# Moving q and k of the next image into the attention, two copies to ScalarE, and MLP matmuls into the output chain of a fused block

### Which function is being tuned?

```python
# after the convolution, y is (32, 784, 96)
y = y + gelu((layernorm(y) * g2 + b2) @ w_fc1 + b_fc1) @ w_fc2 + b_fc2   # 96 -> 384 -> 96
n = layernorm(y)
q, k, v = (n @ W[h] for W in (Wq, Wk, Wv))                # 6 heads of 16
p = softmax(causal(q @ k.T / sqrt(16)))
t = y + (p @ v) @ Wp.T + bp
u = layernorm(t)
g = softmax(u @ gate_w + gate_b), kept for the top 2 of 4 experts, renormalised
out = t + sum_e g[e] * (gelu(u @ w1[e] + b1[e]) @ w2[e] + b2[e])
```

### What was edited?

q and k of image Q are made at steps 18 to 29 of A's attention, in the two banks of the normalisations; the first normalisation of L moves to later steps. v of Q goes to banks 3 and 2, right after the attention, and its copy and that of the residual `t_sb` move from VectorE to ScalarE. In the output chain, three fc1 matmuls (first half) of the next image stand as filling between the steps. The first half of the maxima is turned after score tile 22 into bank 5, the second half after the last tile into bank 4, without the wait for the mixing of the experts. The turning of the gates is put after the second expert's input matmuls. The same statements in the lead-in before the loop, which are moved likewise, are left out here.

```diff
     side = lambda t: ps[0:C, 6 + t, 0:NS[t]]
-    q_bank = lambda t: ps[0:C, t, 0:NS[t]]
-    k_bank = lambda t: ps[0:C, 2 + t, 0:NS[t]]
+    q_bank = k_bank = side
     GATE_BANKS = (6, 7, 4, 5)
     SMAX_FROM = 6
-    TURN_AT = 5 * 6 + 1
...
     PE_SIDE = {0: ("mean", ln2, 0), 1: ("mean", ln2, 1), 9: ("var", ln2, 0), 10: ("var", ln2, 1),
-               22: ("mean", ln1, 0), 23: ("mean", ln1, 1), 31: ("var", ln1, 0), 32: ("var", ln1, 1), 46: ("back", None, 0)}
+               18: ("q", None, 0), 19: ("q", None, 1), 24: ("k", None, 0), 25: ("k", None, 1),
+               30: ("mean", ln1, 0), 31: ("mean", ln1, 1), 39: ("var", ln1, 0), 40: ("var", ln1, 1), 51: ("back", None, 0)}
     DVE_SIDE = {1: ("centre", ln2, 0), 2: ("centre", ln2, 1), 12: ("refine", ln2, 0), 14: ("refine", ln2, 1),
-                23: ("centre", ln1, 0), 24: ("centre", ln1, 1), 34: ("refine", ln1, 0), 37: ("refine", ln1, 1), 48: ("normalise", None, 0)}
-    ACT_SIDE = {13: ("guess", ln2, 0), 14: ("guess", ln2, 1), 34: ("guess", ln1, 0), 35: ("guess", ln1, 1),
-                40: ("affine", ln1, 0), 42: ("affine", ln1, 1)}
+                22: ("q", None, 0), 23: ("q", None, 1), 28: ("k", None, 0), 29: ("k", None, 1),
+                31: ("centre", ln1, 0), 32: ("centre", ln1, 1), 44: ("refine", ln1, 0), 47: ("refine", ln1, 1), 54: ("normalise", None, 0)}
+    ACT_SIDE = {13: ("guess", ln2, 0), 14: ("guess", ln2, 1), 22: ("q", None, 0), 23: ("q", None, 1), 28: ("k", None, 0), 29: ("k", None, 1),
+                43: ("guess", ln1, 0), 44: ("guess", ln1, 1), 49: ("affine", ln1, 0), 51: ("affine", ln1, 1)}
+    V_BANKS = (3, 2)
+    TURN_BANKS = (PV_BANKS[1], PV_BANKS[0])
+    TURN_AFTER = HALF_TILES + 1
+    BANK_BACK = TURN_AFTER + 4
...
+            def v_copy(m, hh):
+                lo, w = HALVES[hh]
+                rows = slice(HEADS * (lo // TT), HEADS * ((lo + w) // TT))
+                act.wait_ge(v_ps_done, m.at(2, hh + 1))
+                nc.scalar.activation(v[:, rows, 0:HD], ps[0:TT, V_BANKS[hh], 0:C * (w // TT)].rearrange("p (r d) -> p r d", d=HD), ACT.Copy).then_inc(v_done, 1)
+            def keep_t(m):
+                nc.scalar.activation(t_prev[:, :], t_sb[:, :], ACT.Copy).then_inc(t_kept, 1)
...
                         affine(L, t)
+                    elif step == "q" and has(k, 2):
+                        if t == 0:
+                            act.wait_ge(q_stored, A.at(16 * PARTS, 16 * PARTS))
+                        q_hi(Q, t)
+                    elif step == "k" and has(k, 2):
+                        if t == 0:
+                            act.wait_ge(k_stored, A.at(16 * PARTS, 16 * PARTS))
+                        k_hi(Q, t)
+                if has(k, 2):
+                    for hh in range(2):
+                        v_copy(Q, hh)
                 for t, (lo, w) in enumerate(HALVES):
...
                 if has(k, 2):
-                    act.wait_ge(q_stored, A.at(16 * PARTS, 16 * PARTS))
-                    for t in range(2):
-                        q_hi(Q, t)
+                    act.wait_ge(t2_done, A.at(2, 2))
+                    keep_t(Q)
                 for t in range(2):
                     ln_square_step(nc, act, ln3, t, NS[t], A.at(2, 0))
-                if has(k, 2):
-                    act.wait_ge(k_stored, A.at(16 * PARTS, 16 * PARTS))
-                    for t in range(2):
-                        k_hi(Q, t)
                 for t in range(2):
...
-            def fc1_half(m, hh):
+            def fc1_part(m, hh, f):
                 lo, w = HALVES[hh]
-                pe.wait_ge(yn_done, m.at(2, hh + 1))
-                for f in range(FC):
-                    if hh:
-                        pe.wait_ge(gelu_done, m.at(2 * FC, f + 1))
-                    nc.tensor.matmul(ps[:, f, 0:w], w_fc1_sb[:, f * P:(f + 1) * P], yn[:, lo:lo + w], start=True, stop=True).then_inc(fc1_done, 1)
+                if f == 0:
+                    pe.wait_ge(yn_done, m.at(2, hh + 1))
+                if hh:
+                    pe.wait_ge(gelu_done, m.at(2 * FC, f + 1))
+                nc.tensor.matmul(ps[:, f, 0:w], w_fc1_sb[:, f * P:(f + 1) * P], yn[:, lo:lo + w], start=True, stop=True).then_inc(fc1_done, 1)
...
             def k_half(m, t):
+                pe.wait_ge(q_rest_done, m.at(2, t + 1))
                 nc.tensor.matmul(k_bank(t), wk_sb[:, :], halves(tn)[t], start=True, stop=True).then_inc(k_ps_done, 1)
...
                     t = lo // TT + c
-                    last = nc.tensor.matmul(ps[0:TT, PV_BANKS[hh], C * c:C * (c + 1)], tn[:, TT * t:TT * (t + 1)], wv_sb[:, :], start=True, stop=True)
+                    last = nc.tensor.matmul(ps[0:TT, V_BANKS[hh], C * c:C * (c + 1)], tn[:, TT * t:TT * (t + 1)], wv_sb[:, :], start=True, stop=True)
                 last.then_inc(v_ps_done, 1)
...
                 pe.wait_ge(max_done, m.at(TILES, HALF_TILES * (half + 1)))
-                nc.tensor.transpose(ps[0:HALF_TILES, OUT_BANK, 0:TT], neg_max[:, HALF_TILES * half:HALF_TILES * (half + 1)],
+                nc.tensor.transpose(ps[0:HALF_TILES, TURN_BANKS[half], 0:TT], neg_max[:, HALF_TILES * half:HALF_TILES * (half + 1)],
                                     ident[0:TT, 0:TT]).then_inc(maxT_ps_done, 1)
...
                     pe.wait_ge(max_rows_loaded, m.at(2 * 16 * PARTS, 2 * 16 * PARTS))
-                if i < 4 and scoreT_bank(i) == OUT_BANK:
-                    pe.wait_ge(max_split, m.at(2, 2))
-                elif i >= 4:
+                if i < 4:
+                    if scoreT_bank(i) == OUT_BANK:
+                        if has(m.k, 0):
+                            pe.wait_ge(mixed_done, Image(m.k, 0).at(len(EUNITS), len(EUNITS)))
+                        else:
+                            pe.wait_ge(t_done, 4)
+                else:
...
+                    pe.wait_ge(max_split, m.at(2, 2))
                 elif i == TRIO_UNITS:
...
                             pe.wait_ge(ln3.out_done, E.at(2, 1 if t == 0 else 2))
-                        if t == 0 and a_on:
-                            pe.wait_ge(v_done, A.at(2, 2))
                         last = nc.tensor.matmul(ps[0:TT, PV_BANKS[0], EXPERTS * t:EXPERTS * (t + 1)], un[:, TT * t:TT * (t + 1)], gate_w_sb[:, :], start=True, stop=True)
...
                                 pe.wait_ge(gate_bc_done, E.at(U, U))
+                        if j == BANK_BACK:
+                            pe.wait_ge(max_split, A.at(2, 1))
                         scores(A, j)
-                if a_on:
-                    pe.wait_ge(k_rest_done, A.at(2, 2))
+                        if j == TURN_AFTER:
+                            turn_max(A, 0)
                 if f_on:
-                    fc1_half(Q, 0)
-                    fc1_half(Q, 1)
+                    if not e_on:
+                        for f in range(FC):
+                            fc1_part(Q, 0, f)
+                    for f in range(FC):
+                        fc1_part(Q, 1, f)
                     fc2_half(Q, 0)
...
                         expert_in(0, f)
-                    gate_turn()
                     for s in range(U):
...
                             smax(6 * s + f)
-                            if 6 * s + f == TURN_AT and a_on:
-                                pe.wait_ge(mixed_done, E.at(U, s))
-                                turn_max(A, 0)
+                        if s == 0:
+                            gate_turn()
                         for f in range(FC):
-                            if 6 * s + FC > TURN_AT > 6 * s and f == 0 and a_on:
-                                pe.wait_ge(max_split, A.at(2, 1))
                             expert_out(s, f)
...
                     if a_on:
-                        pe.wait_ge(mixed_done, E.at(U, U))
                         turn_max(A, 1)
...
                         smax(p)
-                        if p == TURN_AT + 2:
-                            pe.wait_ge(t_done, Q.at(2, 2))
-                            turn_max(A, 0)
-                    pe.wait_ge(max_split, A.at(2, 1))
                     turn_max(A, 1)
...
                             pe.wait_ge(y_loaded, L.at(16, 16))
-                        pe.wait_ge(ln2.out_done, Q.at(2, t + 1))
+                        pe.wait_ge(k_rest_done, Q.at(2, t + 1))
                         mean(ln1, L, yt, t)
...
                         var(ln1, L, t)
+                    elif step == "q" and f_on:
+                        pe.wait_ge(ln2.out_done, Q.at(2, 2))
+                        q_half(Q, t)
+                    elif step == "k" and f_on:
+                        k_half(Q, t)
                     elif step == "back":
...
                         elif f_on:
-                            pe.wait_ge(ln2.out_done, Q.at(2, 2))
+                            pe.wait_ge(k_rest_done, Q.at(2, 2))
                         turn_back(A, 0)
...
+                def fill(f):
+                    if has(k, 3):
+                        fc1_part(L, 0, f)
                 if f_on:
```

(50 more changed lines are left out.)

### What did one profiled run look like?

One profiled execution on the slowest core, in us unless ns is written; L12 is line 12 of the kernel. 1 busy time (PEld: TensorE's weight loads), 2 busy tenths in 40 slices (PEclk: granted clock), 3 DMA queues, 4 the chain that ended last, 5 costly groups with the idle time before them and its releaser, 6 DMA issues. The chain is left out here.

```text
span 11118.9 us, 153823 instructions
## 1 busy us (share of the span) xinstructions
PE 9832.9 (88%) x49193; PEld 5175.5 (47%) x49193; DVE 7369.8 (66%) x11231; ACT 5647.4 (51%) x10509; POOL 4947.8 (44%) x4121
## 2 busy tenths in 40 slices
PE   4999997899999699999789999979999999999998
PEld 2455552355554255555235555434444444444444
DVE  4688884388886468888348888545555555555554
ACT  1566661266664156666136666335445444454454
POOL 0588881188885068888128888501111111111111
PEclk6899998699999589999869999979999999999999
DMA  0000000000000000000000000011211112112111
GB/s 11 0 0 0 0 0 18 0 0 0 0 0 5 13 0 0 0 0 0 18 0 0 0 0 0 5 36 26 33 25 29 30 25 34 25 25 35 24 26 23
DMA packets 67454, 129.99 MB, mean 12 GB/s; under 512 B 29792, under 2 KB 48896, under 8 KB 61184
## 3 DMA queue, kind: packets, MB, share of 16 engines
q1 hardware_dynamic: 67328, 128.39, 6.7%
HBM read 79.21 MB, written 48.22 MB: 11 GB/s over the span
## 5 line engine op out<-in xcount | busy, mean ns | idle before, releaser
L369 POOL TENSOR_TENSOR h_lo<-h,h_hi 128x392 f16<-128x392 f32 x1200 | 1340.7, 1119 | 2361.3 <-ACT h_hi L447 1595.4
L356 POOL TENSOR_TENSOR neg_inv<-neg_inv,neg_x 128x480 f32<-128x480 f32 x1200 | 1784.3, 1487 | 80.2 <-DVE neg_inv L609 80.2
L497 PE MATMUL ps<-h_hi,to_recon_hi 128*128 128x392 f16 x4800 | 1584.7, 330 | 20.0 <-POOL h_lo L369 8.4
L497 PE MATMUL ps<-nu_hi,to_h_hi 128*128 128x392 f16 x4800 | 1586.2, 330 | 15.6 <-DVE nu_lo L615 15.2
L497 PE MATMUL ps<-nu_lo,to_h_hi 128*128 128x392 f16 x4800 | 1584.3, 330 | 0.0
L497 PE MATMUL ps<-h_lo,to_recon_hi 128*128 128x392 f16 x4800 | 1583.3, 330 | 0.0
L497 PE MATMUL ps<-nu_hi,to_h_lo 128*128 128x392 f16 x4800 | 1583.3, 330 | 0.0
L497 PE MATMUL ps<-h_hi,to_recon_lo 128*128 128x392 f16 x4800 | 1583.0, 330 | 0.0
L363 POOL TENSOR_TENSOR h<-h,hsum 128x392 f32<-128x392 f32 x1200 | 1423.6, 1187 | 216.1 <-DVE hsum L636 216.1
L606 DVE SCALAR_TENSOR_TENSOR prod<-ps,guess 128x480 f32<-128x480 f32 x1200 | 787.9, 657 | 740.8 <-ACT guess L415 725.0
L1439 DVE TENSOR_REDUCE neg_max<-ps 112x1 f32<-112x112 f32 (+6 forms) x1344 | 820.1, 622 | 552.9 <-PE ps L1126 540.8
(11 more groups left out here) (209 smaller groups left out, 15283.8 us busy)
## 6 DMA issues: line engine op xcount, KB each, us to landing
q_stack<-q_dram SPq DMA_DIRECT2D x192, 147.0 KB, 7.4
k_stack<-k_dram SPq DMA_DIRECT2D x192, 147.0 KB, 8.2
q_dram<-q_parts SPq DMA_DIRECT2D x96, 147.0 KB
k_dram<-k_parts SPq DMA_DIRECT2D x96, 147.0 KB
xin<-in_x_dram SPq DMA_DIRECT2D x8, 1176.0 KB, 11.0
y_dram<-xin SPq DMA_DIRECT2D x8, 1176.0 KB, 5.7
yt<-y_dram SPq DMA_DIRECT2D x32, 294.0 KB, 12.0
out_dram<-o SPq DMA_DIRECT2D x32, 294.0 KB, 2.6
```

The lines of the kernel that those rows point to most:

```text
L356: nc.gpsimd.tensor_tensor(neg_inv[:, u % RING], neg_inv[:, u % RING], neg_x[:, q, g], ALU.mult).then_inc(nu_done, 1)
L369: nc.gpsimd.tensor_tensor(h_lo[:, q, g], h[:, q, g], h_hi[:, q, g], ALU.subtract).then_inc(h_lo_done, 1)
L497: last = nc.tensor.matmul(out(n), w[:, n], a(n), start=(t == 0), stop=(t == len(terms) - 1), skip_group_check=True)
```

### How fast was the old version?

| what | value |
|---|---|
| median of 3 runs | 11120.48 us |
| profiled execution, its own time | 11120.67 us |
| span of the profile | 11118.9 us |
| TensorE busy (matmuls) | 9832.9 us, 88% |
| VectorE busy | 7369.8 us, 66% |
| ScalarE busy | 5647.4 us, 51% |
| GpSimd busy | 4947.8 us, 44% |
| chain that ended last, by engine | PE 24%, DVE 5%, issue 2%, ACT 2%, DMA 1% |

### Did it help?

Run time went up by 1.4%.

The changed kernel takes 11268.08 us (median of 4 runs, 11266.51 to 11297.54) against 11120.99 us for the kernel before beside it: a ratio of 1.0135, 95% interval 1.0116 to 1.0154. It is 147 us slower, where 28 us more than before had been forecast. The profiled execution took 11266.51 us.

The account below looks back on a forecast made before the run. TensorE was taken to set the pace, about 117 us per image; -0.4 - 1.3 - 1.5 + 4.0 = +0.8 us, plus 0.2 for the clock, about 1.0 us times 30 images, gave 11148 us, range 11055 to 11225.

Parts of the forecast that it names:

- The clock's term: TensorE's clock over one image: a new long idle may bring a second dip, denser gates may remove the old; +0.2 us.
- The old dip: Granted clock of 0.58 from 8157 to 8163, after a sparse stretch, costing some 2.5 us; denser gates may remove it.
- Gates and maxima: Waits per image: the gate columns' wait goes, 1.3 us off; shorter waits around the maxima, 1.5 us off.
- The output chain: Attention's end to fc1's end, about 16.1 us: only 0.4 us shorter, with TensorE idle about 3.8 us before bank 0.
- The attention: q and k, some 2.8 us net, land in 1.36 us of slack; with waits and overlaps 4.0 us longer per image.
- The 0.9 us expected before the turning back: In the attention: the normalisation moved later has fewer steps before the turning back, perhaps 0.9 us more.

### Why was the prediction right on the direction and wrong on the size?

The time went the way that was forecast, slower, but by 147 us instead of 28.

**The main cause is TensorE's clock: of the 5.07 us by which a turn is longer, 3.45 us are low clock and 1.57 us idle time.** Low-clock loss is the length of a stretch times one less the granted clock. The matmuls are the same and would take 103.0 us per turn at full clock in both kernels. Per turn of 117.81 us before and 122.88 after, the idle time rose by 1.57 us and what the low clock costs by 3.45 (4.37 to 7.82). The new low clock lies in two places: 1.08 us more in the chain's stretch, within and behind a new wait of 3.65 us for the first gelu of the next image, and 1.66 us at the attention's beginning, where the clock was full in every turn read of the kernel before and is full in only one of three after. The rest is 0.6 us in fc2 and gates and 0.1 in the experts.

**What lets the clock fall there is not shown, and in the changed kernel it does not fall at either of the two waits that came with q and k in the attention.** q waits 0.82 us for `tn`, the normalised input of q, k and v, and a matmul with v 1.11 us for the copied output. In the changed kernel the attention's low stretch begins 2 us after its start, before either of them, behind a wait of 1.07 us for the last row maximum. The same fall at the same place stands in 8 of 20 attentions of the kernel in which only the turnings of maxima and gates are changed. With q, k and the normalisation behind them at later steps, q no longer waits and the other wait is 0.4 us; the attention takes 41.3 us instead of 44.2, at full clock in every turn read, and the kernel takes 11195.99 us, so that about half of the loss is back. But the wait of 1.07 us is still there, and with matmuls that nobody reads put into the gelu's wait as well, 5 of 20 attentions have the fall again. With q and k alone moved into the attention of the kernel before, the clock does fall at the wait for `tn`, stays at half for 61.4 us in 24 of 30 turns, and the kernel takes 11821.3 us; in the five turns before these, the same wait left it at full. A rival that no run here tests is that the length of the turn decides, and not one wait: several kernels settle to a turn that repeats within 0.02 us (122.88 us with the gelu's wait filled, 119.47 with q and k later, 146.77 with q and k alone).

**The clock's term, +0.2 us per image "on balance", is the step that failed.** The prediction saw a dip of the clock to 0.58 at the end of the gates' stretch, named a second dip behind the new long idle time and a vanished old one as possible, and let them cancel. Measured, the term is 3.45 us, about two thirds of the loss. The old dip did not vanish with denser gates, the one around the long wait of the chain, which had come in every other turn, came in every turn, and a new one, which was not thought of, at the attention's beginning in two turns of three.

**Gates and maxima were right as waits and nothing as time.** The prediction took 1.3 us off for the gates, whose wait goes when other matmuls stand ahead of it, and 1.5 us for the maxima, which no longer wait for the mixing. Idle time fell by 1.47 us in the gates' stretch and 1.19 in the experts', and the wait before the last maxima went from 1.6 to 1.1 us. But with these parts of the change alone the kernel took 11120.62 us against 11121.77 us before: 2.9 us less idle per turn and 3.5 us more low-clock loss. The step read an idle time as a gain, where the clock took it back. Both places of new low clock are already there in that kernel, and against it the changed kernel has 4.5 us more idle time per turn and no more low-clock loss, so that the share of the clock in the 147 us holds against the kernel before alone.

**The output chain, forecast 0.4 us shorter, was close: 0.29 us longer.** That it would end on ScalarE's guesses, table load and a first gelu, and leave TensorE idle for 3.8 us, was right (3.65 us). It gave up about 3 us of work and returned nothing. What was missing is its clock, from 0.89 to 1.97 us. With four matmuls in that wait whose result nobody reads the stretch took 15.50 us at full clock, but the kernel 11287.25 us, as the low clock then fell in every attention.

**The attention, forecast 4.0 us longer, was too low: 6.9.** The forecast was 2.8 us of q and k, 0.8 us of waiting for `tn` and 0.9 before the turning back, less an overlap. At full clock the attention is 5.3 us longer (42.66 against 37.34): 3.5 us more busy (39.33 against 35.79) and 1.8 us more idle. The wait for `tn` was right and the work 0.7 us too low. The 0.9 us expected before the turning back did not come; in its place came the 1.11 us wait for the copied output, since VectorE centres the next image's first normalisation ahead of that copy, and this centring now hangs on k. The remaining 1.6 us are clock.

**Waits cannot be judged one by one here.** With the 1.11 us wait alone taken out of the changed kernel, the kernel took 11301.82 us, 34 us more, as one attention in four ran for 21 us at half clock, from the wait for `tn` on. With the three fc1 matmuls that fill the chain put behind it, the kernel took 11337.66 us, with 2.2 us less idle and 5.4 us more low-clock loss per turn.

What stays open, besides what lets the clock fall, is the other half, 66 us against the kernel before. With q and k later, idle time is back at the level of before (10.49 against 10.44 us) and the low-clock loss is 2.2 us higher, as much as it is higher in the chain's stretch. That is 1.66 us per turn or some 50 us; the traced execution lost another 19 us before the first turn, which starts at 7438.56 us against 7419.56 in the changed kernel. Filling the chain's wait as well gave 11139.4 us in the execution that was traced, but 11190.41 us in the median.

### What carries over to other kernels?

On a kernel that keeps TensorE nearly full, split each stretch into work, idle time and low-clock loss before trusting a sum of waits: an idle microsecond taken out was worth anything from more than one to less than nothing here. Put an operation into a dense stretch only where its inputs have been ready for some steps, since a wait of 0.8 us there was followed by 61.4 us of half clock, though not in every turn. Before a wait is blamed for a low clock, find the place where the low stretch begins and see whether the wait stands ahead of it. When a change removes waits and the time stands still, compare the clock of each stretch over several turns, not the waits.

### What did the runs show of the hardware?

- The clock can stay low while TensorE is busy: half clock for 61.4 us, with matmuls running 57.21 of the 59 us from 8127 to 8186 (29.30 + 27.91). It had fallen after a wait of 0.82 us that followed one of 0.47 us, and in other turns and kernels the same two waits left it at full.
- The low stretch need not begin at the longest or the newest wait. In the changed kernel it begins 2 us behind a wait of 1.07 us, while waits of 0.82 and 1.11 us later in the same attention pass at full clock; with q and k later, the same 1.07 us wait leaves the clock at full in all ten turns read, and in the kernel before, a wait of 1.61 us at the same place does so too.
- The same instructions run with different clocks from turn to turn, in a pattern that repeats: the changed kernel's turns take 120.5, 123.5 and 124.65 us over and over, within 0.05 us, and with the chain's wait filled every turn read takes 122.87 to 122.89 us.
- The low stretches read 0.50 when cut finely, and values such as 0.93 are a mix over a stretch. The Trainium skill ("TensorE: Matmul & The Clock Gate", Part 1) says that only two levels occur, half and full; the trace agrees, with 0.50 from 8127 to 8186 and 1.00 behind it.
- Low-clock loss overstates where the clock is low for long. With q and k alone in the attention, the turn less idle time and loss is 146.76 - 10.48 - 39.21 = 97.1 us, against 103.0: some of that time did not depend on the clock.
